# Swin block on one core: in the MLP stage, centring moves to VectorE and the low half to GpSimd

## The edit

The centring of unit t+5 goes from GpSimd to VectorE, into the place where VectorE made the low half of unit t+3; that low half goes to GpSimd, behind the scaling of unit t+4. The factor SX = 4096 is kept inside the reciprocal deviation, so that the high half is a plain copy and the low half a plain subtraction (TENSOR_TENSOR in place of SCALAR_TENSOR_TENSOR). VectorE waits for GpSimd's low half before the residual addition, because the transpose of the SyncE queue is ordered behind that addition. The first two units, done ahead of the stage, keep their engines.

```diff
-            return nc.vector.tensor_scalar(v, v, -0.5 / C, -0.5 * EPS, ALU.mult, ALU.add)
+            return nc.vector.tensor_scalar(v, v, -0.5 / (C * SX * SX), -0.5 * EPS / (SX * SX), ALU.mult, ALU.add)
...
-        def mlp_centre(pool, u, par):
-            wait(pool, s_mxn, done(u - 2))
-            nc.gpsimd.tensor_tensor(xc[par][:, :, :], x_of(u), spread(of_unit(nmean2, u)), ALU.add).then_inc(s_mxc, 1)
+        def mlp_centre(engine, queue, u, par):
+            wait(queue, s_mxn, done(u - 2))
+            engine.tensor_tensor(xc[par][:, :, :], x_of(u), spread(of_unit(nmean2, u)), ALU.add).then_inc(s_mxc, 1)
...
-            nc.scalar.activation(htok[slot][:, :, 0:C], mxn[slot % 2][:, :, :], ACT.Copy, scale=SX).then_inc(s_mhi, 1)
-
-        def mlp_low(dve, u, slot):
-            dve.wait_ge(s_mhi, done(u))
-            nc.vector.scalar_tensor_tensor(htok[slot][:, :, C:2 * C], mxn[slot % 2][:, :, :], SX,
-                                           htok[slot][:, :, 0:C], ALU.mult, ALU.subtract).then_inc(s_mlo, 1)
+            nc.scalar.activation(htok[slot][:, :, 0:C], mxn[slot % 2][:, :, :], ACT.Copy).then_inc(s_mhi, 1)
+
+        def mlp_low(engine, queue, u, slot):
+            queue.wait_ge(s_mhi, done(u))
+            engine.tensor_tensor(htok[slot][:, :, C:2 * C], mxn[slot % 2][:, :, :], htok[slot][:, :, 0:C],
+                                 ALU.subtract).then_inc(s_mlo, 1)
...
@@ GpSimd's step @@
-                if fresh(t + 5):
-                    mlp_centre(pool, t + 5, 1 - par)
...
                     mlp_scale(pool, t + 4, par)
+                if fresh(t + 3):
+                    mlp_low(nc.gpsimd, pool, t + 3, (slot + 3) % DEEP)
...
@@ VectorE's step @@
                 if exists(t):
                     split(0)
-                if fresh(t + 3):
-                    mlp_low(dve, t + 3, (slot + 3) % DEEP)
+                if fresh(t + 5):
+                    mlp_centre(nc.vector, dve, t + 5, 1 - par)
...
                 if exists(t - 1):
+                    if fresh(t + 3):
+                        dve.wait_ge(s_mlo, done(t + 3))
                     dve.wait_ge(s_y, done(t - 1))
```

More of the change, by code:

```diff
@@ L493, in step @@
                     for u in range(FRONT):
-                        mlp_centre(pool, u, u % 2)
+                        mlp_centre(nc.gpsimd, pool, u, u % 2)
                 if exists(t - 2):
@@ L997, in step @@
                 if isinstance(t, int) and UNITS + 2 <= t < UNITS + 2 + FRONT:
-                    mlp_low(dve, t - UNITS - 2, t - UNITS - 2)
+                    mlp_low(nc.vector, dve, t - UNITS - 2, t - UNITS - 2)
                 if exists(t + 1):
```

## The computation

```python
x1 = shortcut + out                                     # attention, residual
h = _ln(x1, norm2_g, norm2_b)                           # (x - m) / sqrt(v + EPS) * g + b
h = jax.nn.gelu(h @ fc1_w + fc1_b, approximate=False)   # 48 -> 192
h = h @ fc2_w + fc2_b                                   # 192 -> 48
return x1 + h
```

## Baseline

| | before |
|---|---|
| time, median of 3 runs | 1009.28 us (1006.49 to 1010.89) |
| span of the profiled execution | 1007.4 us |
| PE busy, 900 to 950 us | 49.37 of 50 us |
| DVE busy, 900 to 950 us | 50.00 of 50 us |
| ACT busy, 900 to 950 us | 27.45 of 50 us |
| POOL busy, 900 to 950 us | 35.38 of 50 us |
| granted TensorE clock, 900 to 950 us | 1.00 |

### Profiler output for the unedited kernel

One profiled execution on the slowest core, in us unless ns is written; L12 is line 12 of the kernel. 1 busy time (PEld: TensorE's weight loads), 2 busy tenths in 40 slices (PEclk: granted clock), 3 DMA queues, 4 the chain that ended last, 5 costly groups with the idle time before them and its releaser, 6 DMA issues. The chain is left out here.

```text
span 1007.4 us, 45258 instructions
## 1 busy us (share of the span) xinstructions
PE 938.5 (93%) x16004; PEld 754.1 (75%) x16004; DVE 899.8 (89%) x2004; ACT 765.1 (76%) x1736; POOL 788.0 (78%) x984
## 2 busy tenths in 40 slices
PE   1489999999999999999999999999999589999998
PEld 0268888888888888888888888888888446666665
DVE  6768999999999999999999999999897579999997
ACT  1368888888888888888888888888887445555554
POOL 6358888888888888888888888888886677777772
PEclk9999999999999999999999999999999679999999
DMA  2023222222222222222222222222222035555555
GB/s 58 16 71 81 73 77 66 71 78 74 75 66 70 77 76 75 66 70 76 75 76 66 69 76 76 77 68 70 73 65 64 17 74 119 118 112 120 118 112 109
DMA packets 139237, 77.32 MB, mean 77 GB/s; under 512 B 105923, under 2 KB 138980, under 8 KB 139190
## 3 DMA queue, kind: packets, MB, share of 16 engines
q1 hardware_dynamic: 138870, 76.62, 31.5%
q10 hardware_dynamic: 320, 0.07, 0.0%
HBM read 10.48 MB, written 9.63 MB: 20 GB/s over the span
## 5 line engine op out<-in xcount | busy, mean ns | idle before, releaser
L464 POOL TENSOR_TENSOR pl<-p 113x294 f16<-113x294 f32 x512 | 348.5, 692 | 53.7 <-ACT p L561 42.6
L901 DVE TENSOR_REDUCE rowmax<-banks 113x12 f32<-113x588 f32 x256 | 192.7, 753 | 45.3 <-PE banks L716 44.8
L733 PE MATMUL banks<-Qh,KAg 128*128 128x147 f16 x2048 | 218.4, 228 | 0.0
L561 ACT ACTIVATE p<-banks 113x294 f32<-113x294 f32 x512 | 207.7, 419 | 12.1 <-PE banks L733 9.3
L733 PEld LDWEIGHTS banks<-Qh,KAg 128*128 128x128 f16 x2048 | 167.0, 97 | 31.4
L749 PE MATMUL banks<-Vb,p 113*128 113x36 f16 x3072 | 183.7, 180 | 0.9 <-POOL pl L464 0.9
L749 PE MATMUL banks<-Vb,pl 113*128 113x36 f16 x1536 | 169.2, 180 | 0.0
L749 PEld LDWEIGHTS banks<-Vb,p 113*128 113x128 bf16 x3072 | 161.9, 97 | 1.1 <-POOL pl L464 1.1
L701 PE MATMUL banks<-bs_h,idt 113*128 113x294 f16 x512 | 146.8, 294 | 10.4 <-DVE rowmax L901 2.4
L1130 ACT ACTIVATE gel<-banks 128x448 f32<-128x448 f32 (+1 forms) x192 | 90.9, 511 | 83.3 <-PE banks L1161 82.7
L701 PE MATMUL banks<-bt_h,idt 113*128 113x294 f16 x512 | 148.5, 290 | 3.4 <-DMA Qh<-mT 3.0
(11 more groups left out here) (151 smaller groups left out, 2705.2 us busy)
## 6 DMA issues: line engine op xcount, KB each, us to landing
Qh<-QAB SPq DMA_DIRECT2D x192, 98.0 KB, 2.2
Vb<-Vn SPq DMA_DIRECT2D x256, 54.0 KB, 2.0
xres<-in_x SPq DMA_DIRECT2D x64, 147.0 KB, 2.2
KAh<-KA SPq DMA_DIRECT2D x192, 49.0 KB, 1.9
out_y<-ybuf SPq DMA_DIRECT2D x64, 147.0 KB, 2.4
Qh<-mT SPq DMA_DIRECT2D x128, 4.6 KB, 2.2
hT_all<-htok_all SPq DMA_TRANSPOSE x48, 3.0
hT_all<-in_weights SPq DMA_DIRECT2D x1, 278.9 KB
```

The lines of the kernel that those rows point to most:

```text
L464: nc.gpsimd.tensor_tensor(pl[p % 4][:, :, :, 0:N].rearrange("p a w n -> p (a w) n"), p32[p % 4][:, :, :, 0:N].rearrange("p a w n -> p (a w ...
L561: nc.scalar.activation(p32[p % 4][:, :, :, 0:N].rearrange("p a w n -> p w a n"), src, ACT.Exp, scale=1.0 / SB).then_inc(s_exp, 1)
L733: i = nc.tensor.matmul(bank[:, w * COLS:(w + 1) * COLS], KAg[upar][:, 2 * p + w, :, :].rearrange("p g n -> p (g n)"), Qh[upar][:, level, : ...
L901: nc.vector.tensor_reduce(rowmax[:, 2 * p:2 * p + 4, :].rearrange("p (k w) a -> p k (w a)", k=2), sc[0:AP_, :, 0:2 * COLS].rearrange("p k ...
```

## Timing with the edit

New time over old: 1.0032, so close to no change.

The changed kernel takes 1011.40 us (median of 20 runs, 1008.11 to 1014.54) against 1009.14 us before (20 runs). The ratio is 1.0032, with a 95% interval of 1.0022 to 1.0041: slower, by 2.3 us between the two medians and by 3.2 us by the ratio.

The account below looks back on a forecast made before the run. VectorE was taken to set the MLP pace at 3.02 us a step; about 1.9 us of VectorE plus 1.46 of GpSimd gave 3.15 to 3.36, over some 55 steps 7 to 19 us more: 1017 us, range 1003 to 1033.

Parts of the forecast that it names:

- GpSimd would be pushed behind the gl pair: Steady MLP stage: GpSimd's low half falls behind VectorE's last TENSOR_TENSOR, VectorE waits before the residual addition; 7 to 19 us more.
- the engines exclude each other: Steady MLP stage: VectorE instructions reading two SBUF operands and GpSimd's wait for each other; low half 1.05 us against 0.49.
- a TENSOR_TENSOR behind a TENSOR_TENSOR would keep GpSimd out: VectorE's MLP step: GpSimd got in before the SCALAR_TENSOR_TENSOR, not inside the gl pair, so four TENSOR_TENSORs may run back to back.
- the forecast's way to the other side: Strongest way to no slowdown: GpSimd's low half gets in behind the first gl as the centring did; 3.02 us step, 1009 us.
- the price of that order: MLP step: four VectorE instructions about 1.9 us plus two of GpSimd 1.46; 3.36 us without overlap, 3.15 with an overlapping handover.
- GpSimd's low half at 0.73 us: GpSimd in the MLP step: its new low half should cost about 0.73 us, the same as one centring alone.

## Looking back

### Why the prediction was right in its direction and wrong in its size

**The cause of the measured outcome.** The change moves nothing off the path that sets the end, and makes one piece of it a little longer. In the MLP stage VectorE sets the pace, and part of its step is waiting, inside an instruction, for GpSimd. Before, it waited behind GpSimd's centring; now it waits behind GpSimd's low half. The centring takes GpSimd 0.75 us by itself and the low half 0.81. That puts the instruction in which VectorE waits from 1.05 to 1.13 us and the step from 3.019 to 3.096 us. The difference lies in what GpSimd reads as its second input: with the high half (16-bit, in seven runs of 48 values) replaced by the float32 table of means, and all else of the change kept (so that what it makes is no longer a low half), GpSimd's instruction took 0.74 us, VectorE's 1.05, the step 3.019 us, and the kernel 1008.11 us (ratio to before 0.9975). Whether it is the type or the layout of that input stays open. Over some 55 steady steps, 0.077 us is 4.2 us, where the measured ratio is 1.0032, or 3.2 us (2.2 to 4.1). In the two profiled executions the start of the stage is about 1 us shorter after (13.9 us from GpSimd's first instruction of the stage to the first residual addition, against 14.95), but the start varies by more than that: the kernel in which only the scale was moved, with the steady step of before, took 205.0 us for the whole stage in its trace, against 202.2 before. So the missing 1 us isn't explained.

**The direction came out by luck.** The forecast expected a slowdown because GpSimd would be pushed behind the gl pair. That didn't happen in the steady steps. The kernel is slower through a cost that the forecast did not have in its sum, a slightly longer instruction on GpSimd. Its likeliest outcome, slower by over 0.5% (0.48), did not come; the measured 0.32% lies in the band within 0.5%, to which it gave 0.32.

**Right: the engines exclude each other, and the change takes no exclusion away.** The forecast took the low half's 1.05 us (0.49 where GpSimd has no centring left) for waiting. When GpSimd's low half was cut to one seventh, VectorE's centring fell from 1.13 to 0.58 us and the kernel to 1003.26 us. When the centring alone moved to VectorE, and GpSimd kept only its scaling, VectorE did one instruction more in a shorter step (2.92 us, against 3.02 before and 3.10 after the change), and the kernel took 1001.91 us (ratio 0.9919). What the step pays for, besides VectorE's own work, is each GpSimd instruction that VectorE must stand behind. This is what the Trainium skill, "SBUF — State Buffer", section "Who interferes with whom", states: a VectorE instruction with two SBUF inputs contends with a GpSimd instruction that reads SBUF, and one with at most one SBUF input, outside the 2-port performance modes, does not. The traces agree: the residual addition, which has one input in PSUM, keeps its 0.49 us beside GpSimd's scaling, while the centring took 1.13 us beside the low half.

**Wrong: that a TENSOR_TENSOR behind a TENSOR_TENSOR would keep GpSimd out.** The forecast read, from the gl pair, that GpSimd gets in only before the other kind of instruction, let all four VectorE instructions run back to back, and put GpSimd's low half behind them: 0.13 to 0.34 us more a step, 7 to 19 us in all, 1017 us. With the engines left as they were and only the kind of the low half changed, it still took 1.05 us and the step 3.02 us (ratio 1.0005, 0.9991 to 1.0019): GpSimd gets in behind the first gl before either kind. In the changed kernel it does so as well, so the forecast's way to the other side, the old pattern kept, is what came about. One difference between two places in a loop was taken for a rule.

**Wrong: the price of that order, 3.15 to 3.36 us.** The sum took 1.46 us for GpSimd's two instructions and 1.9 for VectorE's four. By the same counting the kernel before would have had 3.36 us too, where it had 3.02; the forecast saw this and leaned to its lower end, but kept a slowdown. Counted from end to end in the rows of before, GpSimd's two hold up the step for 0.61 us each, 1.22 together, and VectorE's four for 0.48, 0.37 and 0.95, 1.80 together: 3.02 us. By this estimate another order of the same six instructions would add nothing by itself; no run here tried it.

**Wrong: GpSimd's low half at 0.73 us.** With the pattern kept, the forecast would have said exactly 3.02 us and 1009 us, because it priced the low half as the centring. It took 0.81 us, and 0.68 us of the step where the centring took 0.61. The profile of before had a hint, in GpSimd's low half of the attention output, whose high half lies in eight runs of 48:

```profile
L497 POOL TENSOR_TENSOR otok<-on,otok 113x384 f16<-113x384 f32 x64 | 59.8, 935 | 49.3 <-ACT otok L619 49.2
```

It took 935 ns on the mean, while 0.75 us for 336 float32 elements, scaled by 384/336, is 0.86 us.

**Not tried:** the added wait of VectorE was not taken away by itself. The trace shows the low half done 1.2 us before the instruction that waits for it, and the kernel with the float32 input, which keeps the wait, has the step of before.

### What to carry to other kernels

When two engines exclude each other, swapping work one for one between them keeps the number of collisions, and leaves only the difference between the lengths of the instructions that collide: look at the length of each on the slower engine by itself, and with its own inputs, their types and their layout. What paid here was to take an instruction off the slower partner altogether: against the changed kernel, 0.42 us more work on the busiest engine (the low half, start to next start) took 0.64 us of waiting out of its centring (1.05 to 0.41 us, start to next start). When an instruction is recorded at twice the length that it has in another stretch of the trace, look for a wait inside it; a busy share of 100% doesn't say that the engine works.

### What the runs showed of the hardware that was not expected

- GpSimd's time depends on what it reads: 112x336 elements took 0.81 us with a float32 input and a float16 one in seven runs of 48, and 0.74 us with two float32 inputs of which one is 7 values spread, the output being float16 both times. The 16-bit type alone is not shown to be the reason. In the trace of the kernel before, 588 elements took no longer with a float16 second input that lies in one piece (L518) than with a float32 one (L517):

```profile
L517 POOL TENSOR_TENSOR htok_all<-htok_all,hT_all x1: 1322/1322/1322, 23.8 to 23.8; 113x588 f32<-113x588 f32 x1
L518 POOL TENSOR_TENSOR bt_l<-htok_all,bt_h x1: 1297/1297/1297, 25.2 to 25.2; 113x588 f16<-113x588 f32 x1
```

- Who goes next when both want to go isn't settled. A waiting GpSimd instruction went ahead between the first gl and the instruction behind it in each steady step shown, even when it had asked only about 0.2 us before the gl's end (903.53 against 903.74, in the kernel whose low half on GpSimd is cut to one seventh). Between the two gl of the pair it never went ahead in the steady steps shown (asked at 904.21, done at 905.59). The kind of instruction isn't the reason, nor that both are gl. Near the end of the changed kernel, where no centring stands between the three gl, GpSimd went ahead between the first and the second of them, and the three took 2.33 us, where they take 1.58 us with no wait (the end of the stage before):

```profile
988.93 2.33 DVE L1208 TENSOR_TENSOR gl<-gel 128x448 f16<-128x448 f32 x3
989.16 1.20 POOL L252 TENSOR_TENSOR htok_all<-xn,htok_all 112x336 f16<-112x336 f32 x1
```

  At the start of the stage of the kernel in which only the scale was moved, the engines being as before, it once went ahead inside the pair (asked at 820.10, done at 820.88; the pair took 1.58 us in place of 1.03). What decides stays open.
- TensorE's own step, 2.87 us at the end of the stage before, is only just under: with VectorE out of its way the step was 2.91 and 2.92 us, with TensorE busy for 139.90 and 139.80 of 140 us at a granted clock of 1.00, the 2.4 GHz level.
